# A graph network's first stage: each block's store of counts is issued by ScalarE instead of SyncE

**Profiler page.** How to read it: one execution, slowest core, us unless ns; L and a number is a source line. 1 busy time by engine, 2 the same in 40 slices (tenths; PEclk the granted TensorE clock), 3 DMA queues, 4 the chain that set the end, 5 groups by cost and what they waited for, 6 DMA issues and landing times.

```text
span 8045.0 us, 106831 instructions
## 1 busy us (share of the span) xinstructions
PE 6020.4 (75%) x32520; PEld 3949.1 (49%) x32520; DVE 5358.9 (67%) x11308; ACT 2437.4 (30%) x2998; POOL 5775.0 (72%) x5857
## 2 busy tenths in 40 slices
PE   5678887777766888888677777777777777777776
PEld 4555555555444555555544444444444444444444
DVE  8998877777755555555376666666666666666666
ACT  2111111111221000000044444444444444444454
POOL 7777666565547777777577777777777777777776
PEclk8899888888888998899788888888888888888888
DMA  4466667777758898898654444444444444444443
GB/s 124 147 203 238 229 227 250 245 251 248 243 197 293 292 311 306 306 321 303 195 168 130 130 128 131 132 132 130 132 133 130 134 134 131 133 135 132 135 132 104
DMA packets 598851, 1523.91 MB, mean 189 GB/s; under 512 B 157137, under 2 KB 290917, under 8 KB 587014
## 3 DMA queue, kind: packets, MB, share of 16 engines
q1 hardware_dynamic: 411075, 1133.17, 41.3%
q0 software_dynamic: 187200, 383.76, 16.2%
HBM read 1374.92 MB, written 141.47 MB: 188 GB/s over the span
## 4 chain that ended last, share of the span: by engine, by line
POOL 37%; issue 12%; DMA 1%; PE 0%; DVE 0%; ACT 0%; POOLq 0%; SPq 0%; DVEq 0%; ACTq 0%
POOL messages_rows L1704 37%; DMA messages_rows<-y_d,src_idx 1%; DVE messages_p_msg L1897 0%; PE messages_p_msg L1782 0%; PE messages_win L1743 0%; PE messages_p_hid L1776 0%; POOLq L1701 0%; ACT messages_gate L1818 0%; DMA messages_sums<-in_message_base 0%; ACT messages_product L1827 0%; ACT L1818 0%; PE messages_win L1544 0%; DVE messages_parts L1891 0%; PE messages_win L1761 0%; DVE messages_piece_stats L1559 0%
## 5 line engine op out<-in xcount | busy, mean ns | idle before, releaser
L1704 POOL DMA_INDIRECT messages_rows<-y_d,src_idx x3125 | 3040.5, 973 | 1002.0 <-issue 947.5
L1110 POOL DMA_INDIRECT sum_x_rows<-in_x,sum_x_edges x1525 | 1567.0, 1028 | 771.0 <-issue 428.1
L1110 POOL DMA_INDIRECT sum_z_rows<-z_d,sum_z_edges x1200 | 1166.2, 972 | 467.2 <-issue 414.7
L1782 PE MATMUL messages_p_msg<-Wm_e,messages_gated 128*128 128x128 f32 x6250 | 1011.5, 328 | 501.7 <-DVE messages_below L1907 501.3
L1782 PEld LDWEIGHTS messages_p_msg<-Wm_e,messages_gated 128*128 128x128 f32 x6250 | 934.7, 237 | 879.6 <-issue 878.4
L1897 DVE TENSOR_TENSOR messages_p_msg<-messages_p_msg,messages_rows 128x1024 f32<-128x1024 f32 x391 | 481.6, 1232 | 1211.3 <-DMA messages_rows<-y_d,src_idx 1026.7
L1212 PE MATMUL sum_x_build<-sum_x_key_hot,sum_x_low_hot 128*128 128x490 bf16 (+2 forms) x2900 | 846.3, 379 | 268.4 <-DVE sum_x_counts L1408 260.4
L1814 ACT ACTIVATE messages_parts<-messages_p_msg 128x1024 bf16<-128x1024 f32 x391 | 400.1, 1023 | 1815.1 <-DVE messages_p_msg L1897 1815.1
L1232 PE MATMUL sum_z_p_loaded<-sum_z_split,sum_z_counts 128*128 128x384 bf16 x2744 | 786.1, 343 | 157.9 <-DMA sum_z_split<-z_parts_d 154.7
L1232 PE MATMUL sum_x_p_prod<-sum_x_split,sum_x_counts 128*128 128x385 bf16 x2744 | 695.7, 348 | 191.0 <-DMA sum_x_split<-x_parts_d 169.0
L1408 DVE SCALAR_TENSOR_TENSOR sum_x_counts<-sum_x_counts,sum_x_build 128x980 f32 (+3 forms) x635 | 647.5, 1020 | 286.4 <-PE sum_x_build L1212 275.8
(11 more groups left out here) (273 smaller groups left out, 9093.4 us busy)
## 6 DMA issues: line engine op xcount, KB each, us to landing
sum_x_split<-x_parts_d SPq DMA_DIRECT2D x392, 675.5 KB
sum_z_split<-z_parts_d SPq DMA_DIRECT2D x392, 675.5 KB
messages_when<-in_edge_weight SPq DMA_DIRECT2D x391, 512.0 KB, 4.0
messages_attr<-in_span_attr SPq DMA_DIRECT2D x391, 256.0 KB
counts_d<-sum_x_counts SPq DMA_DIRECT2D x28, 3136.0 KB
sum_z_counts<-counts_d SPq DMA_DIRECT2D x56, 1568.0 KB
messages_rows<-y_d,src_idx POOLq DMA_INDIRECT x3125
sum_x_rows<-in_x,sum_x_edges POOLq DMA_INDIRECT x1525
```

The costliest lines, as they stand in the source:

```text
L1110: nc.gpsimd.indirect_dma_start(out=rows[:, s % depth, j, :], out_offset=None, in_=table, in_offset=bass.IndirectOffsetOnAxis(ap=edges[:, b ...
L1704: nc.gpsimd.indirect_dma_start(out=rows[:, g % SPAN_DEPTH, j, :], out_offset=None, in_=d["y"], in_offset=bass.IndirectOffsetOnAxis(ap=src_ ...
L1782: last = nc.tensor.matmul(p_msg[:, j * P:(j + 1) * P], gated[:, g % SPAN_GATEDS, j * P:(j + 1) * P], t.Wm_e[:], start=True, stop=True)
```

**Timings so far.**

- median of 3 runs: 8055.47 us (8047.52 to 8071.15)
- span of the profiled execution: 8045.0 us
- busy, whole span: PE 6020.4, DVE 5358.9, ACT 2437.4, POOL 5775.0 us
- stores of counts: 28 of 3,136 KB, issued from 310.7 to 2289.7 us
- DMA, whole span: 1523.91 MB, mean 189 GB/s

**Reference program.**

```python
def _mean_agg(h, src, dst, deg_inv):
    summed = jax.ops.segment_sum(h[src], dst, num_segments=N_NODES)
    return summed * deg_inv[:, None]

def _sage_conv(h, src, dst, deg_inv, W_self, W_neigh, b):
    h_neigh = _mean_agg(h, src, dst, deg_inv)
    return h @ W_self + h_neigh @ W_neigh + b

h = _sage_conv(x, src, dst, deg_inv, W_self1, W_neigh1, b1)
h = jax.nn.relu(h)
h = _sage_conv(h, src, dst, deg_inv, W_self2, W_neigh2, b2)
x = _layernorm(x + h)
# then messages over the same edges, and a second layer norm
```

**Modification.** In the slot in which a block's counts are complete, the wait for them and the store are taken out of SyncE's program and put into ScalarE's, ahead of the copies of finished products. The store stays one transfer with the same source, destination and semaphore.

```diff
@@ sync
-                    for b in plan.built:
-                        if plan.block_end[b] == s:
-                            sp.wait_ge(copied, plan.unit_end[b])
-                            sp.dma_start(d["counts"][b], counts_of(b)[:]).then_inc(counts_stored, 16)
@@ scalar
+                for b in plan.built if first else []:
+                    if plan.block_end[b] == s:
+                        act.wait_ge(copied, plan.unit_end[b])
+                        nc.scalar.dma_start(d["counts"][b], counts_of(b)[:]).then_inc(counts_stored, 16)
                 for b in copied_at[s]:
                     act.wait_ge(split_used, plan.chunks * (plan.pass_of[b] + 1))
```

**Effect.** The kernel needs nearly the same time, 0.39% less.

| | before | changed |
|---|---|---|
| median | 8054.44 us (8042.24 to 8073.81, 6 runs) | 8023.93 us (8019.16 to 8028.63, 6 runs) |
| ratio | | 0.9961, 95% interval 0.9947 to 0.9975 |
| span of the profiled execution | 8045.0 us | 8017.5 us |
| last product of the first stage copied | 2339.18 us | 2294.44 us |
| first gather of the third stage | 4023.6 us | 3996.9 us |

What follows compares the result with a forecast made beforehand. The prediction took the first stage to be bound by TensorE and VectorE alternating, VectorE the fuller; leaning to turns by piece (10 to 20 us) plus the store's freed wait, it forecast about 25 us gained, 8,030 us, range 7,965 to 8,075 us.

Steps and rivals of the forecast that it cites:

- What bounds the stage: First stage: TensorE and VectorE alternate closely; TensorE waits 169.0 us for split loads, running dry behind a store, holding up VectorE.
- Sharing the engines: Store beside loads on the same full 16 engines: sharing by bytes, a load takes about 4 us and most of 169.0 us goes.
- Turns by piece: Store rows of 25 KB against a load's 5.4 KB: load ends almost with the store, only 10 to 20 us go; favoured.
- The store no longer waits for SyncE: Part of the 25 us gain: SyncE stops in 5 loads for 21.86 us right behind the store's wait.
- How much of a stall reaches the end: First stage, if engines shared by bytes: 60% reaches the end, since VectorE is the fuller engine, that is 100 us.
- The gain reaches the end in full: The first stage ends at a barrier, so its gain reaches the kernel's end in full.
- The forecast gain: Whole kernel: about 25 us gained, to 8,030 us; chance 0.45 for faster by over 0.3%.
- The way to the other side: Store's large pieces slow loads under way and gathers, 1 us in each of 28 blocks, 8,083 us; slower by over 0.3%: 0.15.

**Why the prediction was right.**

The main cause of the 30.5 us: the store of a block's counts, 3.1 MB, and the loads of x that TensorE's products need no longer stand in one queue, and the store leaves earlier. Before, the next load moved its first piece 11.9 us after the store's issue, when the store was as good as through, and landed after 14.4 us. With the change the store itself begins to move after 0.85 us in place of 3.6, as it has no loads ahead of it, and the load begins after 7.5 us, beside the last quarter of the store, and lands after 12.2 us (medians over the 28 blocks). TensorE's stall behind each store ended 15.9 us after the store's issue before and 13.5 us after it with the change, its waits for these loads fell from 169.0 to 135.4 us, and VectorE's waits for TensorE from 275.8 to 227.9 us. How much of the gain is the second queue and how much the earlier place in the order, no run parts.

- **What bounds the stage.** The prediction saw TensorE run dry behind each store, and VectorE held up with it. That holds: with 27 of the 28 stores left out the waits for the loads fell from 169.0 to 33.5 us, and the time from about 8,054 to 7,886 us. The stall that it read for one block began at 1432.06 us, 6.25 us ahead of the matmul at 1438.31, and not at 1431.6.
- **Sharing the engines.** The prediction said that the same bytes over the same full engines would let a load beside the store end almost with it, and not after half that time. That holds: the store lands 12.0 us after its issue at the median, the load at 12.2 us, the stall ends at 13.5 us, and in the 12 us behind a store the engines moved 370 GB/s (369 before). The Trainium skill (DMA: Bandwidth & Descriptors, Queues, rings and completion order) says that SyncE and ScalarE each own one ring on each of the same 16 engines, and no engines of their own; by that a second queue reorders and adds no rate, and the trace agrees.
- **Turns by piece.** The reason given was that the engines take turns of one piece, 25 KB of the store against 5.4 KB of a load. The turns fit the traces: once a load moves beside the store, 984 of its pieces start against 826 of the store's. What the prediction left out is that the load doesn't start when it is issued: its first piece came 4.8 us after its issue, against 0.96 us with no store about, and by then 31.5 of the store's 128 pieces were left. That is why a store in pieces of 12.5 KB, in one transfer, changed nothing (8013.71 us, 137.7 us of waits): the load again started 4.8 us late, and the 74.5 pieces left were fewer than its own 128. With 1.8 KB the time was 7989.35 us, with 103.8 us of waits. The same section of the Trainium skill says that an engine takes turns between the rows by packet, of some 9 to 17 descriptors. A load has 8 pieces on each engine, so turns of that many pieces would let it through in one. The traces show shorter ones: where pieces are put to engines by their times, those of one queue come in runs of 1.4 at the mean while both queues wait (25 and 12.5 KB). Here the measurement decides. What holds the load back for its first 4.8 us stays open.
- **The store no longer waits for SyncE.** The prediction put some of the gain to this. It is neither shown nor refuted. The store does leave earlier in the order: over the 28 blocks 27 loads fewer, in sum, had been issued ahead of it. With SyncE's wait for the counts kept beside ScalarE's store the time was 8010.75 us, so SyncE's own freed wait brought nothing, but the store left as early there; with the store on SyncE behind its slot's loads, later in the order, it was 8061.88 us, as before. A store earlier in SyncE's queue wasn't run.
- **How much of a stall reaches the end.** It was put at 60%, with VectorE as the fuller engine; that term was too small. The change took away 33.6 us of TensorE's waits and its last product of the first stage came 44.7 us sooner; leaving out the stores took away 135.5 us and brought 153.7 us. VectorE's spare time in the later blocks is itself waiting for TensorE, so it isn't a cushion. Part of what goes beyond the waits is TensorE's granted clock, which was 1.00 ahead of the stall in the 15th block and 0.50 behind it, in either kernel: for the same matmuls it was busy 1576.31 us before, 1571.45 with the change and 1549.80 without the stores. Only in the first seven blocks, with VectorE busy 549.41 of 600 us, did the change gain next to nothing (3.1 us).
- **The gain reaches the end in full.** In the two traces it didn't: of 44.7 us 26.7 were left at the start of the third stage, mostly since the second, the same in both kernels, took 14.8 us longer in that one execution. At the medians 30.5 us reached the end.
- **The forecast gain.** 25 us were forecast and 30.5 us measured. That the two are so near is partly luck: the share that reaches the end was put too low, the load's late start was left out, and the part for the store's earlier leaving has no run that sizes it.
- **The way to the other side.** Loads under way were to be slowed. They weren't: TensorE's stalls that ended 5 to 10 us after a store summed to 5.1 us before and to none with the change. There was mostly no load to slow, as the last one had been issued 15.0 us ahead of the store at the median, against 0.4 us before. The gathers weren't slowed either: a piece of theirs took 159 ns at the median in the 12 us behind a store, before and with the change. ScalarE's issue cost it 0.33 us for each store.

What stays open is what holds a load back for 4.8 us when a store in the other queue is under way, and how the gain divides between the second queue and the store's earlier place.

**What to carry to other kernels.**

A large store that stands ahead of small urgent loads in one queue holds those loads until it is through; moving it behind them in the same queue gained nothing here (8061.88 us against 8060.54), from another engine, whose queue it also entered earlier, it took back 30.5 of 168 us, and with pieces of 1.8 KB in one transfer there some 64 us. Price the cause first by leaving the transfer out, and don't expect a queue to add rate where the engines are full. Make pieces small by the layout, within one transfer: cutting the store into transfers held the issuing engine for some 6 us a store with seven (0.9 us each), and 17 us with eight of 16 partitions.

**What the runs showed of the hardware.**

- A store of 3.1 MB took 326 ns to issue in one transfer. As seven transfers of 128 partitions it held the issuing engine for 4 to 8 us; as eight of 16 partitions, 13.5 to 18.0 us (2,275 ns each at the median), and the engines then moved 230 GB/s in the 12 us behind a store where they had moved 370. ScalarE's own work stood still meanwhile, and the kernel became 1.5% slower.
- Beside a 3.1 MB store in ScalarE's queue, a load issued on SyncE's moved its first piece 4.8 us after its issue (5.0 us with 1.8 KB pieces), against 0.96 us with no store about. After that the two queues moved nearly piece for piece, 984 to 826 with pieces of 25 KB and 2,394 to 2,367 with 12.5 KB, against 5.4 KB of the load.
- TensorE's granted clock was 1.00 (2.4 GHz) ahead of a stall of 6.25 us and 0.50 (1.2 GHz) in the 4 us in which it took up work again, and alike around one of 7.51 us.
- Between queues the size of the contiguous pieces mattered, within one queue small ones didn't help: sevenths of a store took 33 us off the changed kernel from ScalarE's queue and added 25 us to the kernel before from SyncE's.
- Between 25 KB and 12.5 KB pieces there was no difference, between 12.5 KB and 1.8 KB 24 us (8013.71 and 7989.35 us), though with the latter the second stage's loads had the same small pieces.
